# A recommendation tower on one core: two tiles gathered whole, a ninth one-hot table, and pairwise products on 108 unpadded columns

### What does this kernel compute?

```python
# 26 tables with rows of 128 (1000 to 125000 rows each), ids (2048, 26), dense (2048, 128)
e = jnp.stack([tbl_f[ids[:, f]] for f in range(26)], axis=1)
combined = jnp.concatenate([e, dense[:, None, :]], axis=1)          # 27 features
interact = jnp.einsum('bfd,bgd->bfg', combined, combined)
z = interact[:, triu_i, triu_j]                                      # 351 pairs
h = jnp.concatenate([z, dense], axis=1)
h = jnp.maximum(h @ W_top1 + b_top1, 0.0)                            # 479 -> 512
h = jnp.maximum(h @ W_top2 + b_top2, 0.0)                            # 512 -> 256
y = h @ W_top3                                                       # 256 -> 1
```

### What was edited?

The first and the last tile get all 26 tables by gather (units of 8, 8, 8 and 2), and the tiles between get nine tables by one-hot lookup and 17 by gather (units of 8, 8 and 1). So there are 63 lookups (before 64), in pairs of tiles that begin with tile 1, and 290 gathers (before 288). The head does 8 lookups before the first products (before 9). `ct` has no padding, so the stationary operand of the products has 108 columns (before 128, of which 20 are padding) and the four results lie in 108 partitions. Each engine copies one bank of a unit, whole, into `z` with one instruction (before two diagonal blocks by two), and the diagonal blocks are picked when `z` is stored, which now happens for each tile. The one-hot ring has 10 buffers (before 12), and the scratch for dynamic DMA is set to 4096 (before the default).

```diff
-ONE_HOT = [0, 1, 4, 8, 9, 13, 17, 21]
+ONE_HOT = [0, 1, 4, 8, 9, 13, 17, 21, 23]
-OH_BUFS = 12
+OH_BUFS = 10
-LOOKUPS = (TILES // 2) * NO
-HEAD_LOOKUPS = NO + 1 + NO % 8
+LOOKUPS = (TILES // 2 - 1) * NO
+HEAD_LOOKUPS = 8
+def gathered_from(t):
+    return 0 if t in (0, LAST) else NO
+def t_units(t):
+    return [(a, min(T_UNIT, TABLES - a)) for a in range(gathered_from(t), TABLES, T_UNIT)]
 def lookups_until(n):
-    return min(LOOKUPS, HEAD_LOOKUPS + n * NO // (2 * GAPS))
+    gaps = GAPS * (LAST - 3) + 3
+    return min(LOOKUPS, HEAD_LOOKUPS + -(-n * (LOOKUPS - HEAD_LOOKUPS) // gaps))
...
-        ct = sb("ct", [P, 2, GROUPS, SBLK, FPAD])
-        z = sb("z", [P, 2, NF, HALF_G])
+        ct = sb("ct", [P, 2, GROUPS, SBLK, NF])
+        z = sb("z", [P, 2, GCOLS, GROUPS])
...
+        def gram_view(t, gu, b):
+            return ring[UNIT_NO["G", t, gu] % 2][0:GCOLS, b, 0:4 * GCOLS].rearrange("p (g c) -> p g c", g=4)
+        def z_view(t, gu, b):
+            at = gu * G_PER_UNIT + 4 * b
+            return z[0:GCOLS, t % 2, :, at:at + 4].rearrange("p c g -> p g c")
...
-                    sp.dma_start(z_dram[b][:, :, s, :], z[32 * s:32 * s + NF, b % 2, 0:ZCOLS, 0:n * GROUPS]).then_inc(
-                        z_stored[b % 2], 16)
+                for s in range(SBLK):
+                    sp.dma_start(z_dram[b][:, :, s, at:at + GROUPS],
+                                 z[s * NF:(s + 1) * NF, t % 2, s * NF:s * NF + ZCOLS, :]).then_inc(z_stored[t % 2], 16)
...
-                    left = ct[:, t % 2, g].rearrange("p s f -> p (s f)")
-                    cols = SBLK * NF
-                    mm = pe.matmul(ring[n % 2][:, i // 4, (i % 4) * cols:(i % 4 + 1) * cols], left,
-                                   ct[:, t % 2, g, :, 0:NF], start=True, stop=True)
+                    four = ct[:, t % 2, g].rearrange("p s f -> p (s f)")
+                    mm = pe.matmul(ring[n % 2][0:GCOLS, i // 4, (i % 4) * GCOLS:(i % 4 + 1) * GCOLS], four, four,
+                                   start=True, stop=True)
...
+            transposes(0, 3)
...
                         mlp_piece(NB - 3, N1 + N2)
+                        transposes(LAST, 3)
...
-                act.copy(z_view(t, gu, 0), gram_view(t, gu, 0))
-                act.copy(z_view(t, gu, 1), gram_view(t, gu, 1)).then_inc(ring_read_act, 1)
+                act.copy(z_view(t, gu, 0), gram_view(t, gu, 0)).then_inc(ring_read_act, 1)
...
-                dve.tensor_copy(z_view(t, gu, 2), gram_view(t, gu, 2))
-                dve.tensor_copy(z_view(t, gu, 3), gram_view(t, gu, 3)).then_inc(ring_read_dve, 1)
+                dve.tensor_copy(z_view(t, gu, 1), gram_view(t, gu, 1)).then_inc(ring_read_dve, 1)
...
-    nc = bacc.Bacc("TRN2", target_bir_lowering=False, num_devices=1)
+    nc = bacc.Bacc("TRN2", target_bir_lowering=False, num_devices=1, dynamic_dma_scratch_size=4096)
```

More of the change, by code:

```diff
@@ L45 @@
 GROUPS = P // SBLK
-FPAD = 32
+GCOLS = SBLK * NF
 ROW_BUFS = 3
 T_UNIT = 8
-T_UNITS = [(a, min(T_UNIT, NG - a)) for a in range(0, NG, T_UNIT)]
-NT = len(T_UNITS)
-DVE_UNIT = 1
+NT = 4
 G_UNITS = 4
@@ L57 @@
 NB = len(BATCHES)
-HALF_G = 2 * GROUPS
 NK = (NF - 1) // 2
@@ L73, in batch_of, with gathered_count @@
     return t // 2 if t < LAST else NB - 1
+def gathered_from(t):
+    return 0 if t in (0, LAST) else NO
+def t_units(t):
+    return [(a, min(T_UNIT, TABLES - a)) for a in range(gathered_from(t), TABLES, T_UNIT)]
+def gathered_count(t, u):
+    return 16 * sum(t_units(v)[u][1] for v in range(t % ROW_BUFS, t + 1, ROW_BUFS) if u < len(t_units(v)))
 def lookups_until(n):
-    return min(LOOKUPS, HEAD_LOOKUPS + n * NO // (2 * GAPS))
+    gaps = GAPS * (LAST - 3) + 3
+    return min(LOOKUPS, HEAD_LOOKUPS + -(-n * (LOOKUPS - HEAD_LOOKUPS) // gaps))
 def gap_lookups(t, g):
@@ L97, in gap_pieces @@
     return pieces
-UNITS = [("T", 0, u) for u in range(NT)]
+UNITS = [("T", 0, u) for u in range(len(t_units(0)))]
 for _t in range(TILES):
@@ L107 @@
     if _t < LAST:
-        UNITS += [("T", _t + 1, 1), ("T", _t + 1, 2)]
+        UNITS += [("T", _t + 1, u) for u in range(1, len(t_units(_t + 1)))]
 UNIT_NO = {u: n for n, u in enumerate(UNITS)}
@@ L114, in act_reads @@
     kind, _, u = UNITS[n]
-    return kind == "G" or u != DVE_UNIT
+    return kind == "G" or u % 2 == 0
 def dve_reads(n):
     kind, _, u = UNITS[n]
-    return kind == "G" or u == DVE_UNIT
+    return kind == "G" or u % 2 == 1
 def act_read_count(n):
@@ L134, in by_act @@
 def by_act(q, c):
-    return q < NO and c in ACT_CHUNKS
+    return q < HEAD_LOOKUPS and c in ACT_CHUNKS
 def act_made_count(q, c):
-    return sum(by_act(a, d) for a in range(min(q, NO)) for d in range(CHUNKS)) + sum(
+    return sum(by_act(a, d) for a in range(min(q, HEAD_LOOKUPS)) for d in range(CHUNKS)) + sum(
         by_act(q, d) for d in range(c + 1))
@@ L198, in dlrm @@
         idx = sb("idx", [P, TILES, TABLES], I32)
-        raw = z[:].rearrange("p h f g -> p (h f g)")[:, 0:RAW_BUFS * CHUNKS * DIM].rearrange(
+        raw = z[:].rearrange("p h c g -> p (h c g)")[:, 0:RAW_BUFS * CHUNKS * DIM].rearrange(
             "p (r n) -> p r n", r=RAW_BUFS)
@@ L222, in dlrm @@
         row_no_made = sem("row_no_made")
-        padding_made = sem("padding_made")
         weights_loaded = sem("weights_loaded")
@@ L257, in transposed_unit, with gathered_rows @@
         def transposed_unit(t, u):
-            first, n = T_UNITS[u]
+            first, n = t_units(t)[u]
             src = ring[UNIT_NO["T", t, u] % 2][:].rearrange("p b n -> p (b n)")[:, 0:n * P]
[L261 to L272, removed]
+            return ct_features(t, first, n), src.rearrange("p (k s g) -> p k s g", k=n, s=SBLK)
+        def gathered_rows(t, f):
+            if f < NO:
+                return looked_up[:, 1].rearrange("p k n -> p (k n)")[:, f * DIM:(f + 1) * DIM]
+            return rows[:, t % ROW_BUFS, f - NO, :]
+        def gram_view(t, gu, b):
[3 more added lines that the diff above has]
+            return z[0:GCOLS, t % 2, :, at:at + 4].rearrange("p c g -> p g c")
         def z_free(eng, t, gu):
-            b = batch_of(t)
-            if gu == 0 and t == BATCHES[b][0] and b >= 2:
-                eng.wait_ge(z_stored[b % 2], 16 * SBLK * (b // 2))
+            if gu == 0 and t >= 2:
+                eng.wait_ge(z_stored[t % 2], 16 * SBLK * (t // 2))
         def ids_bank(q):
@@ L285, in table_bank @@
         def table_bank(q):
-            return (mlp[0] if q < NO and q % 2 else table_out)[:, 0, :]
+            return (mlp[0] if q < HEAD_LOOKUPS and q % 2 else table_out)[:, 0, :]
         def acc(b, j):
@@ L300, in _, with store_z, load_pairs @@
         def _(sp):
-            def regroup(b):
-                t, n = BATCHES[b]
[L304 to L309, removed]
-                    sp.dma_start(z_dram[b][:, :, s, :], z[32 * s:32 * s + NF, b % 2, 0:ZCOLS, 0:n * GROUPS]).then_inc(
-                        z_stored[b % 2], 16)
+            def store_z(t):
+                b = batch_of(t)
+                last = UNIT_NO["G", t, G_UNITS - 1]
+                sp.wait_ge(ring_read_act, act_read_count(last))
+                sp.wait_ge(ring_read_dve, dve_read_count(last))
+                at = (t - BATCHES[b][0]) * GROUPS
+                for s in range(SBLK):
+                    sp.dma_start(z_dram[b][:, :, s, at:at + GROUPS],
+                                 z[s * NF:(s + 1) * NF, t % 2, s * NF:s * NF + ZCOLS, :]).then_inc(z_stored[t % 2], 16)
+            def load_pairs(b):
+                t, n = BATCHES[b]
                 if b >= 2:
                     sp.wait_ge(mlp_filled, PIECES * (b - 2) + N1)
-                sp.wait_ge(z_stored[b % 2], 16 * SBLK * (b // 2 + 1))
+                for tile in range(t, t + n):
+                    sp.wait_ge(z_stored[tile % 2], 16 * SBLK * (tile // 2 + 1))
                 cols = n * P
@@ L352, in _ @@
                 sp.dma_start(dst, src).then_inc(weights_loaded, 16)
-            for b in range(NB):
-                regroup(b)
+            for b, (t, n) in enumerate(BATCHES):
+                for tile in range(t, t + n):
+                    store_z(tile)
+                load_pairs(b)
                 if b >= 1:
@@ L372, in _ @@
                     pool.wait_ge(idx_loaded[t], 16)
-                for u, (first, n) in enumerate(T_UNITS):
+                for u, (first, n) in enumerate(t_units(t)):
                     if t >= ROW_BUFS:
-                        pool.wait_ge(ring_filled, UNIT_NO["T", t - ROW_BUFS, u] + 1)
-                    for i in range(first, first + n):
-                        f = GATHERED[i]
+                        old = min(max(0, first + n - 1 - gathered_from(t - ROW_BUFS)) // T_UNIT,
+                                  len(t_units(t - ROW_BUFS)) - 1)
+                        pool.wait_ge(ring_filled, UNIT_NO["T", t - ROW_BUFS, old] + 1)
+                    if t == LAST and u == 0:
+                        pool.wait_ge(placed, LAST - 2)
+                    for f in range(first, first + n):
```

(94 more changed lines are left out.)

### Where does the old version spend its time?

One profiled execution on the slowest core, in us unless ns is written; L12 is line 12 of the kernel. 1 busy time (PEld: TensorE's weight loads), 2 busy tenths in 40 slices (PEclk: granted clock), 3 DMA queues, 4 the chain that ended last, 5 costly groups with the idle time before them and its releaser, 6 DMA issues.

```text
span 435.0 us, 7629 instructions
## 1 busy us (share of the span) xinstructions
PE 401.2 (92%) x2876; PEld 367.7 (85%) x2876; DVE 308.5 (71%) x651; ACT 215.7 (50%) x475; POOL 279.5 (64%) x297
## 2 busy tenths in 40 slices
PE   2788998989999999999999999999999999969957
PEld 2667898989898899989999889889998999859846
DVE  2888699998867877688777877788778876311500
ACT  3896264636363544536263635436363635435422
POOL 7877777777777777777777777777777776000000
PEclk9988599999999999999999999999999999989987
DMA  7982111142124312251124211251124311221120
GB/s 194 223 251 77 56 54 50 55 121 85 54 69 112 91 56 57 67 149 55 54 64 123 88 50 57 81 136 53 56 67 116 90 55 49 47 54 17 35 49 2
DMA packets 42602, 34.95 MB, mean 80 GB/s; under 512 B 31646, under 2 KB 36471, under 8 KB 42558
## 3 DMA queue, kind: packets, MB, share of 16 engines
q0 software_dynamic: 9216, 18.89, 15.3%
q1 hardware_dynamic: 32630, 14.92, 14.0%
q10 hardware_dynamic: 720, 0.66, 0.5%
HBM read 28.68 MB, written 5.76 MB: 79 GB/s over the span
## 4 chain that ended last, share of the span: by engine, by line
PE 77%; DVE 8%; POOL 5%; DMA 5%; issue 3%; SPq 2%; ACT 0%; POOLq 0%
PE ring L458 24%; PE table_out L421 13%; PE table_out L422 12%; PE mlp L474 10%; PE mlp L482 6%; PE ring L443 5%; POOL rows L378 4%; PE mlp L476 3%; DVE one_hot L674 3%; PE spread_ids L389 2%; DMA z_dram<-z 2%; DVE z L693 2%; DVE z L692 2%; DMA rows<-in_tbl,idx 2%; PE mlp L486 1%
## 5 line engine op out<-in xcount | busy, mean ns | idle before, releaser
L378 POOL DMA_INDIRECT rows<-in_tbl,idx x288 | 276.8, 961 | 87.6 <-issue 85.8
L674 DVE TENSOR_SCALAR one_hot<-spread_ids,row_no 125x256 fp32r<-125x256 f32 x484 | 194.9, 474 | 3.5 <-issue 1.7
L421 PE MATMUL table_out<-one_hot,tab_hi 125*128 125x256 f32 x480 | 128.1, 302 | 8.1 <-ACT one_hot L551 3.8
L458 PEld LDWEIGHTS ring<-ct 128*128 128x128 f32 x1024 | 123.2, 193 | 5.6 <-issue 3.5
L458 PE MATMUL ring<-ct 128*128 128x108 f32 x1024 | 125.1, 276 | 0.1
L422 PE MATMUL table_out<-one_hot,tab_lo 125*128 125x256 f32 x480 | 120.8, 286 | 0.0
L421 PEld LDWEIGHTS table_out<-one_hot,tab_hi 125*128 125x128 f32 x480 | 92.4, 193 | 16.1 <-issue 5.0
L692 DVE COPY z<-ring 27x216 f32<-27x216 f32 x64 | 34.2, 534 | 84.8 <-PE ring L458 84.5
L422 PEld LDWEIGHTS table_out<-one_hot,tab_lo 125*128 125x128 f32 x480 | 93.0, 194 | 0.0
L561 ACT COPY z<-ring 27x216 f32<-27x216 f32 x64 | 34.7, 542 | 62.6 <-PE ring L458 62.6
L474 PE MATMUL mlp<-pairs,w_sb 117*128 117x256 f32 (+1 forms) x216 | 50.5, 373 | 9.6 <-DMA pairs<-z_dram 9.6
(11 more groups left out here) (40 smaller groups left out, 198.7 us busy)
## 6 DMA issues: line engine op xcount, KB each, us to landing
z_dram<-z SPq DMA_DIRECT2D x28, 175.5 KB
rows<-in_tbl,idx POOLq DMA_INDIRECT x288, 2.5
z<-in_tbl SPq DMA_DIRECT2D x8, 448.0 KB
pairs<-z_dram SPq DMA_DIRECT2D x14, 117.0 KB
pairs<-z_dram SPq DMA_DIRECT2D x7, 104.0 KB
w_sb<-in_W_top SPq DMA_DIRECT2D x1, 702.0 KB
z_dram<-z SPq DMA_DIRECT2D x8, 87.8 KB
dense_t<-in_dense_cols ACTq DMA_DIRECT2D x5, 128.0 KB, 2.2
```

What stands on the lines that cost most here:

```text
L378: pool.indirect_dma_start(rows[:, t % ROW_BUFS, i, :], None, tables[f], bass.IndirectOffsetOnAxis(ap=idx[:, t, f:f + 1], axis=0)).then_inc ...
L421: pe.matmul(table_bank(q), tab_hi[0:CROWS, k, c, :], hot, start=(c == 0), stop=False)
L458: mm = pe.matmul(ring[n % 2][:, i // 4, (i % 4) * cols:(i % 4 + 1) * cols], left, ct[:, t % 2, g, :, 0:NF], start=True, stop=True)
L674: dve.tensor_scalar(one_hot[:, (q * CHUNKS + c) % OH_BUFS, :], ids_bank(q)[0:CROWS, q % 2, :], row_no[0:CROWS, c:c + 1], None, ALU.is_equa ...
```

### How fast was the old version?

| | |
|---|---|
| median of 3 runs | 435.63 us |
| profiled execution | 436.8 us, span 435.0 us |
| TensorE matmul (PE) busy | 401.2 us, 92% |
| TensorE weight load (PEld) busy | 367.7 us, 85% |
| VectorE (DVE) busy | 308.5 us, 71% |
| ScalarE (ACT) busy | 215.7 us, 50% |
| GpSimd (POOL) busy | 279.5 us, 64% |
| mean granted TensorE clock | 0.969 |
| DMA | 34.95 MB, mean 80 GB/s |

### What happened to the run time?

Run time went down by 3.0%.

The changed kernel takes 424.06 us (median of 4 runs, 421.80 to 425.15); the kernel before took 437.07 us in the same comparison. The ratio is 0.9703, 95% interval 0.9653 to 0.9753: 13.0 us less. The forecast was 17 us less, 418.5 us, and 424.06 lies in the stated range.

What follows compares the result with a forecast made beforehand. TensorE was taken to set the time. From 435.6 us, 17.5 for shorter loads and 2 for one lookup came off, 1.5 for transposes and a wait and 1 for gaps were added: 418.6, predicted as 418.5 us, between 411 and 429.

Steps and rivals of the forecast that it cites:

- The step with the weight load: Product matmuls on TensorE: 20 fewer stationary columns take about 17 ns from each of 1024 start-to-start distances, 17.5 us less.
- about 0.12: Product matmuls in units before the kernel's end: they were said to start about 0.12 us apart.
- one lookup less -2: Lookups on TensorE: one fewer saves 16 matmuls at 0.12 us, 2 us.
- two transposes and the last unit's wait +1.5: TensorE: two more transposes and the wait for the last tile's fourth unit before its products cost about 1.5 us.
- two lookups in a gap +1: Four gaps holding two lookups with ten one-hot buffers: TensorE may wait for VectorE, together 1 us.
- The copies into z: Copies of product results into z: as many elements for each engine as before, and off the path.
- the round trip through DRAM at the end: End of the kernel: the round trip through DRAM stays as it is.
- The strongest way to the other side: GpSimd's gathers: smaller scratch slows issue to 1.5 us each, last landing near 440 us, kernel some 480 us.
- The other disappointment that was named: Product weight loads: cost doesn't shrink with 20 columns less, kernel some 434 us; called likelier than the 480 us case.

### Why the direction was right and the gain 4 us smaller than forecast

**The cause of the gain.** The kernel became faster because each of the 1024 product matmuls loads 108 stationary columns instead of 128. With those 20 columns loaded again and everything else of the change kept, the kernel took 437.29 us instead of 424.06 and was as long as the kernel before (ratio 1.0025, 0.9991 to 1.0059).

**The step with the weight load: mechanism right, size a little off.** The prediction reasoned that the moving side isn't the limit of a product matmul, that a load costs 0.88 ns per column, and that 20 fewer take 17 ns from each start-to-start distance, 17.5 us in all and nearly all on the path. The term is the one that was mis-sized. With the 20 columns loaded again the medians are 13.2 us apart (437.29 and 424.06, from two comparisons); by the ratios to the kernel before (1.0025 and 0.9703 of 436 us) it is 14.0 us, with some 11 to 17 us left open by the two intervals. So the term was 3.5 to 4.3 us too large, nearly all or all of the miss of 4 us.

Where these microseconds are can be read from the two profiles. First, the distance. In the last tile, from which 113 ns had been read, it fell by the forecast 17 ns (7.20 to 6.13 us for 64). But the units of 16 in the other tiles stand 110 ns apart inside and not "about 0.12", which is a unit's length with the tail of its last matmul, and they went from 1.77 to 1.52 us, start to next start: 15.6 ns, or 16.0 us for all 1024. Between the starts of tile 4 and tile 14, 40 units, the kernel with 128 columns needs 233.9 us and the changed one 224.5, 0.235 us per unit, and that would be 15.0 us over all 64. Second, not every unit is on the path. TensorE waits for the pairs of tiles 12 and 13 from DRAM in the middle of tile 14, first with 128 columns, then with 108:

```profile
387.13 1.85 PE L508 MATMUL mlp<-pairs,w_sb 117*128 117x256 f32 x6 [2.93 <-DMA pairs<-z_dram]
```

```profile
376.58 2.93 PE L505 MATMUL mlp<-pairs,w_sb 117*128 117x256 f32 x6 [3.85 <-DMA pairs<-z_dram]
```

From the start of tile 13's last product unit to the end of this wait are 13.9 us with 128 columns (from 373.27) and 14.0 us with 108 (from 362.58). So the shorter units in between only made the wait longer, and from tile 14 to tile 15 the two kernels need 28.6 and 28.3 us. Third, the head: from tile 0 to tile 4 the gain is 2.5 us for 16 units, among waits and a clock that differ from run to run, and tile 0 starts 1.0 us later with 108 columns.

How far the gain could go on is another matter: with 96 columns loaded the load shortened from 177 to 166 ns, but a unit only from 1.68 to 1.64 us.

The Trainium skill says in "TensorE: Matmul & The Clock Gate", section "LDWEIGHTS (loading the stationary operand)", that a load's time grows with its columns, as P / 1.2 ns, and not with the contraction; an estimate from that page is 16.7 ns for 20 columns. The traces agree in the slope, 0.8 to 0.9 ns per column (193, 177 and 166 ns for 128, 108 and 96 columns); the recorded lengths themselves are some 86 ns longer than P / 1.2, and no run here varied the contraction of a load of the products. The Trainium skill says on the same page, section "Back-to-back issue gap", that the spacing of matmuls in a stream is set by both the load and the matmul; the run with 96 columns agrees, where the load became 11 ns shorter and the spacing only some 2.5 ns (0.04 us for a unit of 16).

**Everything else: forecast +0.5 us, measured +1.1 us.** The other parts (one lookup less -2, two transposes and the last unit's wait +1.5, two lookups in a gap +1) show in the kernel with 128 columns loaded, which differs from the kernel before by all of them and took 0.25% more, 1.1 us with an interval of -0.4 to +2.6. The net was right within that interval, but what made it up wasn't foreseen. In the profiles the kernel with 128 columns starts tile 4 6.0 us later than the kernel before, needs 5.5 us less from tile 4 to tile 14 (37 lookups instead of 39, 170 transposes instead of 180), 1.1 us more from tile 14 to tile 15, where the last tile's extra transposes are, and 1.0 us less from there to the end. Three steps of the prediction are touched by this:

- The lookups. One is saved over the whole kernel, as forecast, but they are done earlier: the one that the head saves is done in tile 0, as the first gap holds two, so that both kernels have done 13 when tile 1 begins. TensorE's waits for VectorE's blocks, where it goes on to spread the next ids, rose by 2.0 us (1.6 to 3.6), where 1 us was forecast for the gaps with two lookups. The wait for the last tile's fourth unit, priced at 1.5 us together with two transposes, took 0.91 us.
- The first tile, gathered whole, was given no price. TensorE waits 2.45 us for the third unit's gathers, the clock stays at one half (granted 0.65 between 34 and 60 us, before 0.76), and tile 1 starts 4.5 us late in the profile. In a kernel that leaves out the wait for the gathers of tile 0's third and fourth transposes unit, tile 1 starts at 69.9 us; with the third unit moved behind the eighth lookup at 70.4; with VectorE also making the ninth lookup's blocks before its copy of the fourth unit, at 69.3. The four profiled kernels that have the wait start it at 72.6 to 75.3 us. Between 34 and 60 us those four were granted 0.65 to 0.82, the three without it 0.87 to 0.93. The wait isn't all of it: in the changed kernel the clock had fallen before it began, and the kernel before, which waits 1.3 us for gathers, at 33 us, was granted 0.76.
- The copies into z were called off the path, and the round trip through DRAM at the end was to stay as it is. Neither is quite so: TensorE's waits for VectorE's copies of products fell from 5.6 to 2.6 us, and from the end of the last products to the end of the last wait for pairs are 11.1 us, where it was 12.2 (11.4 with 128 columns). What shortened the round trip wasn't tested.

**How much of the head reaches the end isn't settled.** The three kernels without the wait took 421.26, 422.99 and 421.54 us; the changed kernel, which has it, took 424.06, and the same with twelve one-hot buffers 423.45. That leans to 0.5 to 3 us, but the ratios to the kernel before (0.9685, 0.9709, 0.9711 against 0.9703 and 0.9720) overlap entirely. It is a loss seen in the traces, and not one that the times prove.

**The strongest way to the other side didn't come.** The smaller scratch for dynamic DMA was feared to hold GpSimd back to one gather per 1.5 us, a price that no run shows. A gather is still issued every 1.25 us with 0.30 us between two, and the last starts at 371.9 us, while the last tile's transposes of gathered tables 9 and on come after 390 us. The copies into z didn't become dearer: VectorE's take 930 ns where two took 534 and 544. The z stores by tile raise the packets from 42,602 to 62,729, and TensorE's waits for pairs stayed (9.6 us before, 8.6 after). The ring of 10 one-hot buffers costs nothing that the times show: with 12 the kernel took 423.45 us. The other disappointment that was named, that a load wouldn't get cheaper with 20 columns less, didn't come either: 193 ns became 177.

### What carries over to other kernels?

When a stream of matmuls has a short moving side, find out from the distance between starts whether the load or the moving side sets it; if it is the load, padding in the stationary operand is paid for in every matmul, and taking it out pays only down to some width: here 20 columns gave 15.6 ns and the next 12 gave 2.5. Read the distance as start to next start in the units that the kernel mostly consists of, not from one stream at its end. Multiply the gain per matmul only by the matmuls that the end waits for: those that run while TensorE's next work is on its way through DRAM give it back as a longer wait. If work is moved to gathers at the start, count when the n-th gather lands against TensorE's order, because a short wait there can cost clock as well: the kernels that waited 1.9 to 3.8 us for gathers ran at 0.65 to 0.82 of the clock between 34 and 60 us, those that didn't at 0.87 to 0.93.

### What of the hardware was not expected

- The load of the stationary operand shortens steadily (193, 177, 166 ns for 128, 108, 96 columns), but the distance inside a unit doesn't: about 110, 95 and 92 ns, worked out as the unit less its last matmul, (1.93 - 0.28)/15, (1.68 - 0.26)/15 and (1.64 - 0.26)/15.
- The head of the same order of work differs by 2.7 us between two profiles, the changed kernel's and that with twelve one-hot buffers (tile 1 at 75.3 and at 72.6 us). TensorE's wait for the third unit's gathers ends at 43.2 and at 41.4 us, so 1.8 us are there by then; 1.0 us more comes up to the first products.
- The clock fell to 1.2 GHz though no single gap before it was long: in the changed kernel it fell at 38 us, in a gap of 0.79 us between two matmuls of a lookup, after waits of 1.51 and 0.77 us. The 3.18 us of the first product unit are its 1.68 us at full clock, nearly doubled.
